# Gate transposes and logits of a mixture of experts moved into the state loop of the layer before it

## The chip, the cores and the metric

The kernel runs on one core of one Trainium2 chip, in one launch. The metric is the device time of one execution in microseconds (us). The engines named here are TensorE (PE in the profile, its weight loads PEld), VectorE (DVE), ScalarE (ACT), GpSimd (POOL) and SyncE (SP, which issues most of the DMAs).

## The reference

Four blocks follow one another, each with a residual and a layer norm, on x of 8 batches x 512 tokens x 256 features, all fp32:

```python
x = _layernorm(x + _L0_attn_ref(x, ...))    # Mamba block, 512 channels, 16 states
x = _layernorm(x + _L0_ffn_ref(x, ...))     # 8 experts, top-1 routing
x = _layernorm(x + _L1_attn_ref(x, ...))    # a second Mamba block
x = _layernorm(x + _L1_ffn_ref(x, ...))     # butterfly feed-forward
...
def _L0_ffn_ref(x, Wg, bg, W1, b1, W2, b2):
    gate_logits = jnp.einsum('btd,de->bte', x, Wg) + bg
    gate_scores = jax.nn.softmax(gate_logits, axis=-1)
    top1_idx = jnp.argmax(gate_scores, axis=-1)
    ...
```

A Mamba block projects x to u and z, runs a causal convolution over u, and scans a state of 16 values per channel along the 512 tokens: h = exp(delta A) h + delta B u, y = C h. Then y is gated with z and projected back. The change concerns the gate logits of the expert block: x, normalised after the first Mamba block, times Wg of 256 x 8.

## The kernel before

x stays in SBUF as 128 partitions x 32 row tiles x 256; a batch is four row tiles (TT = 4). Every engine runs its own instruction list: mamba(0), experts(), mamba(1), last_layer(). The lists are tied by semaphores alone, so the order within an engine is the order in the code.

**The state loop.** `mamba(lay)` runs over 8 batches (B) of 32 steps (STEPS). A step takes one chunk of 128 channel and state pairs. ScalarE makes its decays into `ring` (`decays`, L790 and L792), POOL its input terms (`input_terms`, L562), VectorE scans them (`scan`, L1319) and multiplies with C into `prod` (`read_out`, L1329; POOL does every fourth at L574). TensorE sums four steps' products into a bank of `y` (`state_sum`, L1083 and L1087), five steps behind, and VectorE gates a finished bank of `y` with z (`gate`, L1336) and signals y_free. `ring` has two slots, so ScalarE can be two steps ahead at the most.

**What runs beside it.** While batch g runs, the front part of batch g+1 and the back part of batch g-1 are put between the steps by tables written out by hand: PE_AT, ACT_AT, DVE_AT and POOL_AT name the step behind which each piece stands in the list of its engine. On TensorE these are the z projections (Z, L1049, steps 0 and 2), the transposes of x (T, L972, step 4), the input projections (X, L1012, steps 6 and 11), the convolutions (conv, L1023, steps 8, 9, 13, 14) and the output projection (out, L1064, from step 21). On ScalarE they are the copies out of PSUM that go with them: xT at step 6 (L704), xs at 8 and 13 (L736), the convolution's output at 10, 11, 15, 16 (L743). ScalarE normalises the batch before at step 31 (L800). Within a step an engine's own step work comes first. Of the eight PSUM banks `ring` takes four, `y` two and `pj` two; the pieces beside the loop go through `pj`.

**Behind layer one.** The last batch ends with its state sum, gate product, output projection, residual (L1345), statistics (L1351) and, on VectorE, `norm_apply` (L1362), which raises norm_done to 8. TensorE's `experts()` then makes the gate logits of all eight batches: SP copies a batch's rows to `g_rows` (L397) as soon as it is normalised and one of two slots is free, `gate_T` transposes them (L1151), ScalarE copies the columns to `g_cols` (L871), `gate_logits` multiplies with gate_w into one bank (L1160). SP then issues the loads for the butterfly weights and for layer two (L442 to L450). When all logits are there, VectorE runs the routing (L1436 to L1484), POOL scatters the rows to their experts with 32 indirect DMAs (L623), and the expert tiles begin.

Of the kernel before, what the change touches and what calls it, by code (L numbers as in the profile page):

```python
# [5 lines left out]
ALU = mybir.AluOpType  # L6
# [10 lines left out]
def build(nc, hbm, out):  # L17
    P = 128
# [3 lines left out]
    C = DI // P  # L22
# [20 lines left out]
    with ctx:  # L43
# [31 lines left out]
        zero_row = sb("zero_row", [P, 1, D])  # L75

# [33 lines left out]
        with ExitStack() as own:  # L110
# [30 lines left out]
            with ExitStack() as prep:  # L141
                def sb3(name, shape, dt=FP32):
                    return prep.enter_context(nc.sbuf_tensor(name, shape, dt))
                DA = D + 1
                bf_w = sb3("bf_w", [P, 2, 4 * F // 2])
                bf_m = sb3("bf_m", [P, 2, F])
                bf_t = sb3("bf_t", [P, 2, F])
                far_w = sb3("far_w", [P, 2, FAR, FB // 2, 4])
                w_exp = sb3("w_exp", [P, FB, DA])
                va = sb3("va", [P, FB, DA])  # L150
                vb = sb3("vb", [P, FB, DA])
                far_t = sb3("far_t", [P, 2, FB // 2, DA])
                m_T = sb3("m_T", [P, FB, P])

                gate_w = sb3("gate_w", [P, K, E])
                gate_b = sb3("gate_b", [P, 1, E])
                g_rows = sb3("g_rows", [P, 2, TT, D])
                g_cols = sb3("g_cols", [P, 2, K, L])
# [55 lines left out]
        g_loaded = [sem("g_loaded0"), sem("g_loaded1")]  # L214
        g_rows_free, g_cols_free = sem("g_rows_free"), sem("g_cols_free")
        gT_ps, gT_sb = sem("gT_ps"), sem("gT_sb")
        route, gate_exp, picked, ranked, routed = (sem("route"), sem("gate_exp"), sem("picked"), sem("ranked"),
# [36 lines left out]

        W_DMAS = 3 + Q
# [11 lines left out]
        EARLY = 4  # L267

# [33 lines left out]
        def _(sp):  # L302
# [88 lines left out]
            def load_gate_rows():  # L391

                with sp.Fori(0, B // 2) as h:
                    for s in range(2):
                        ge_alone(sp, norm_done, 2 * h + s + 1)
                        sp.wait_ge(g_rows_free, 2 * h + s + 1)
                        sp.dma_start(g_rows[:, s, :, :].rearrange("p i d -> p (i d)"),  # L397
                                     batch_rows(2 * h + s)).then_inc(g_loaded[s], 16)

# [34 lines left out]
            def experts():  # L434
                sp.wait_ge(y_summed, GROUPS * B)
                for dst, src in (
                    (gate_w[:, :, :], hbm["gate_w"].rearrange("(k p) e -> p k e", p=P)),
                    (gate_b[:, 0, :], hbm["gate_b"].broadcast_to([P, E])),
                ):
                    sp.dma_start(dst, src).then_inc(gate_loaded, 16)  # L440
                load_gate_rows()
# [46 lines left out]
            sp.dma_start(x[:, TT:NT, :], rows[:, TT:NT, :]).then_inc(x_loaded, 16)  # L488
            state_rows(0)
# [210 lines left out]
        def _(act):  # L700
# [102 lines left out]

            def mamba(lay):
# [23 lines left out]
                for b in range(B):  # L828
                    g = b + lay * B
                    for s in range(STEPS):  # L830
# [27 lines left out]
                        if b and s == ACT_AT["norm"]:  # L858
                            normalise(b - 1, norm_no("mamba", lay, b - 1))
                        if lay and s == ACT_AT["expert"] and b + EARLY < B:  # L860
                            normalise(b + EARLY, norm_no("expert", 0, b + EARLY))

            def experts():

                with act.Fori(0, B // 2) as h:
                    for s in range(2):
                        p = 2 * h + s
                        act.wait_ge(g_cols_free, p + 1)
                        for k in range(K):
                            act.wait_ge(gT_ps, K * p + k + 1)  # L870
                            nc.scalar.activation(g_cols[:, s, k, :], banks[2 * s + k][:, :], ACT.Copy  # L871
                                                 ).then_inc(gT_sb, 1)
# [87 lines left out]
        def _(pe):  # L960
# [109 lines left out]
            def state_sum(g, n):  # L1070
# [5 lines left out]
                if j == 0:  # L1076
                    ge(pe, y_free, C * g + c - 1)
                    pe.wait_ge(skip_made, C * (g // B + 1))
                    pe.wait_ge(u_ready, g + 1)
                    pe.wait_ge(stack_made, Q - 1)  # L1080
                    for q in range(Q):
                        rows = slice(DL * q, DL * (q + 1))
                        nc.tensor.matmul(y[rows, c % 2, :], skip[rows, c, :], half(u, g)[rows, c, :],  # L1083
                                         start=True, stop=False, tile_position=(DL * q, DL * q))
# [5 lines left out]
                m.then_inc(y_summed, 1)  # L1090

            def mamba(lay):
# [12 lines left out]
                for b in range(B):  # L1105
                    g = b + lay * B
                    for s in range(STEPS):
# [21 lines left out]
                        if b:  # L1129
                            for i in range(TT):  # L1130
                                if s == PE_AT["out"][i]:
                                    project(g - 1, i)
                state_sum(g, GROUPS - 1)
                for i in range(TT):
                    project(g, i)
                if lay == 1:
# [4 lines left out]
            def experts():  # L1141
                pe.wait_ge(y_free, C * B)
                pe.sem_inc(g_rows_free, 2)
                pe.sem_inc(g_cols_free, 2)
                pe.wait_ge(gate_loaded, 32)

                def gate_T(s, h):
                    pe.wait_ge(g_loaded[s], 16 * (h + 1))
                    for k in range(K):
                        for i in range(TT):  # L1150
                            t = nc.tensor.transpose(banks[2 * s + k][:, i * P:(i + 1) * P],  # L1151
                                                    g_rows[:, s, i, k * P:(k + 1) * P], ident[:, :])
                        t.then_inc(gT_ps, 1)

                def gate_logits(p, s):
                    pe.wait_ge(gT_sb, K * (p + 1))
                    pe.sem_inc(g_rows_free, 1)
                    for i in range(TT):
                        for k in range(K):
                            m = nc.tensor.matmul(banks[4][:, bass.ds((p * TT + i) * E, E)],  # L1160
                                                 g_cols[:, s, k, i * P:(i + 1) * P], gate_w[:, k, :],
                                                 start=(k == 0), stop=(k == K - 1))
                    m.then_inc(g_cols_free, 1)

                gate_T(0, 0)
                with pe.Fori(0, B // 2 - 1) as h:
                    gate_T(1, h)
                    gate_logits(2 * h, 0)
                    gate_T(0, h + 1)
                    gate_logits(2 * h + 1, 1)  # L1170
                gate_T(1, B // 2 - 1)
                gate_logits(B - 2, 0)
                gate_logits(B - 1, 1)

# [137 lines left out]
        def _(dve):  # L1312
# [109 lines left out]
            def experts():  # L1422
                step = [0]

                def link(i):
# [7 lines left out]
                dve.wait_ge(g_cols_free, B + 2)  # L1433
                dve.wait_ge(moe_const, 8)
                te = [P, NT, E]
                link(V.tensor_tensor(out=lg[:, :, :], in0=banks[4][:, 0:NT * E].rearrange("p (t e) -> p t e", e=E),  # L1436
                                     in1=gate_b[:, :, :].broadcast_to(te), op=ALU.add))
# [192 lines left out]
```

## Time and profile before

| | us |
|---|---|
| median of 3 runs | 2652.03 (2646.77 to 2652.27) |
| profiled execution | 2649.07 |
| its span, first to last instruction | 2647.3 |
| DVE busy | 1886.6 (71%) |
| POOL busy | 1875.2 (71%) |
| PE busy | 1841.1 (70%) |
| ACT busy | 1314.2 (50%) |

The program has four stages, and no engine is busy in all of them: the state loops of the two layers keep DVE and POOL at 90% or more, the experts and the last block keep PE there. The shares of the whole span say little. A stage must be read by itself, and between two stages the one wait that ends last.

### The profile page before, as it was taken

The page shows a single profiled execution, that of the slowest core. Times are in us where ns is not written, and L with a number is a line of the kernel's source. Part 1 is how long each engine was busy: PE and PEld are TensorE (multiplying, and loading weights), DVE is VectorE, ACT ScalarE, POOL GpSimd, SP SyncE. Part 2 cuts the span into 40 slices and gives each one's busy share as a digit, 9 for nine tenths or more (in the row PEclk, how much of TensorE's full clock was granted, in tenths as well). Part 3 has the DMA queues.
Part 4 walks back from the last instruction along what each step waited for, and adds up shares of the span by engine and source line. Part 5 has one row for each costly group of instructions (what it writes and reads, how often), then busy time and mean ns, then how long its engine had stood idle before and what let it go on. Part 6 is the DMA issues. An engine that isn't in the chain of part 4 may idle for free. (4 is left out here: it accounts for less than half of the span.)

```text
span 2647.3 us, 27814 instructions
## 1 busy us (share of the span) xinstructions
PE 1841.1 (70%) x8664; PEld 895.7 (34%) x8664; DVE 1886.6 (71%) x1471; ACT 1314.2 (50%) x2446; POOL 1875.2 (71%) x1018
## 2 busy tenths in 40 slices
PE   5667757667675371999996357676766767438998
PEld 2212212222221161888882112222122221114665
DVE  0999999999999924000032699999999999993222
ACT  3667566675665420222233364656667567542221
POOL 0999999999999906880002689999999999980000
PEclk8868878788787665999997678787888878769999
DMA  5763544535446134785632635354353544612000
GB/s 154 191 163 94 130 107 113 142 96 128 103 108 150 41 122 175 286 280 187 204 110 71 165 76 133 88 135 111 91 147 97 127 103 104 151 40 76 32 32 24
DMA packets 196863, 323.31 MB, mean 122 GB/s; under 512 B 32497, under 2 KB 84081, under 8 KB 194434
## 3 DMA queue, kind: packets, MB, share of 16 engines
q1 hardware_dynamic: 190498, 294.52, 41.6%
q0 software_dynamic: 6240, 27.27, 2.9%
q8 instruction: 60, 0.98, 0.2%
q14 instruction: 65, 0.53, 0.1%
HBM read 256.18 MB, written 57.15 MB: 118 GB/s over the span
## 5 line engine op out<-in xcount | busy, mean ns | idle before, releaser
L562 POOL TENSOR_TENSOR dbu<-du_rep,rows_bc 128x1024 f32<-128x1024 f32 x512 | 1193.3, 2358 | 117.5 <-DMA du_rep<-chunk_scratch 86.2
L1319 DVE TENSOR_TENSOR_SCAN ring<-ring,dbu 128x1024 f32<-128x1024 f32 x384 | 876.5, 2282 | 34.8 <-ACT ring L792 33.2
L792 ACT ACTIVATE ring<-delta_rep,a_neg 128x512 f32<-128x512 f32 (+1 forms) x1024 | 658.3, 674 | 1.2 <-issue 0.2
L1329 DVE TENSOR_TENSOR prod<-ring,rows_bc 128x1024 f32<-128x1024 f32 x384 | 469.9, 1224 | 13.2
L1087 PE MATMUL y<-prod,stack 128*32 128x512 f32 x2048 | 344.9, 806 | 185.5 <-DVE prod L1329 98.8
L790 ACT ACTIVATE ring<-zero_col 128x1 f32<-128x1 f32 x512 | 87.5, 171 | 654.8 <-DVE prod L1329 556.0
L574 POOL TENSOR_TENSOR prod<-dbu,rows_bc 128x1024 f32<-128x1024 f32 x128 | 301.7, 2357 | 28.6 <-DVE dbu L1319 28.6
L1319 DVE TENSOR_TENSOR_SCAN dbu<-ring,dbu 128x1024 f32<-128x1024 f32 x128 | 291.8, 2279 | 32.4 <-ACT ring L792 32.4
L1083 PE MATMUL y<-u,skip 32*32 32x512 f32 x512 | 100.5, 867 | 284.7 <-DVE prod L1329 260.0
L1496 DVE TENSOR_TENSOR yt<-pj,b 128x512 f32<-128x512 f32 x23 | 15.9, 691 | 330.4 <-PE pj L1212 330.4
L1087 PEld LDWEIGHTS y<-prod,stack 128*32 128x32 f32 x2048 | 67.0, 134 | 441.5 <-issue 268.2
L521 POOL TENSOR_SCALAR ve<-mv 128x4 f32<-128x4 f32 x32 | 7.3, 227 | 292.8 <-DVE mv L1355 291.6
L1049 PE MATMUL pj<-xT,w_in 128*128 128x512 f32 x256 | 147.6, 729 | 91.6 <-ACT yz L774 87.1
L1023 PE MATMUL pj<-xs,taps 32*32 32x509 f32 (+3 forms) x1792 | 200.3, 589 | 6.7 <-ACT xs L736 6.6
L1212 PE MATMUL pj<-w,hid 128*128 128x256 f32 x736 | 162.7, 379 | 0.0
L544 POOL TENSOR_TENSOR taps<-stack,conv_w 128x512 f32<-128x512 f32 x2 | 2.1, 1046 | 216.3 <-DMA y_sorted<-yt 209.9
L1212 PEld LDWEIGHTS pj<-w,hid 128*128 128x128 f32 x736 | 138.1, 190 | 17.9
L1039 PE MATMUL pj<-xd_row,w_dt 16*128 16x512 f32 (+1 forms) x112 | 87.0, 917 | 80.2 <-ACT delta L760 51.5
L1012 PE MATMUL pj<-xT,w_in 128*128 128x512 f32 x224 | 115.0, 661 | 29.0 <-ACT xT L704 29.0
L1083 PEld LDWEIGHTS y<-u,skip 32*32 32x32 f32 x512 | 11.7, 122 | 344.8 <-DVE prod L1329 294.4
L1561 DVE TENSOR_TENSOR x<-x,pj 128x512 f32 x16 | 11.0, 687 | 162.6 <-PE pj L1291 162.6
L1049 PEld LDWEIGHTS pj<-xT,w_in 128*128 128x128 f32 x256 | 57.4, 236 | 199.2 <-ACT yz L774 112.5
(178 smaller groups left out, 2635.7 us busy)
## 6 DMA issues: line engine op xcount, KB each, us to landing
delta_rep<-chunk_scratch SPq DMA_DIRECT2D x256, 256.0 KB, 4.4
du_rep<-chunk_scratch SPq DMA_DIRECT2D x256, 256.0 KB, 7.2
w<-in_W SPq DMA_DIRECT2D x46, 1024.0 KB, 5.8
rows_bc<-xdbl_scratch SPq DMA_DIRECT2D x256, 128.0 KB, 2.8
chunk_scratch<-delta SPq DMA_DIRECT2D x64, 256.0 KB, 2.2
chunk_scratch<-du SPq DMA_DIRECT2D x64, 256.0 KB, 2.8
bf_w<-in_up_w POOLq DMA_DIRECT2D x7, 1024.0 KB, 7.6
bf_w<-in_down_w POOLq DMA_DIRECT2D x7, 1024.0 KB, 6.9
```

The costliest lines, as they stand in the source:

```text
L562: nc.gpsimd.tensor_tensor(out=dbu[:, t % DBU, :, :], in0=du_rep[:, c % 2, i:i + 1, :].broadcast_to([P, 2, L]), in1=rows_bc[:, 0, 2 * j:2 * ...
L574: nc.gpsimd.tensor_tensor(out=prod[:, t % PRODS, :, :], in0=dbu[:, t % DBU, :, :], in1=rows_bc[:, 1, 2 * j:2 * j + 2, :], op=ALU.mult).the ...
L790: nc.scalar.activation(ring[:, s % 2, 1, 0:1], zero_col[:, :], ACT.Copy)
L792: a = nc.scalar.activation(ring[:, s % 2, i, i:L], delta_rep[:, c % 2, q, i:L], ACT.Exp, scale=a_neg[:, c, q, 2 * j + i:2 * j + i + 1])
L1012: i = nc.tensor.matmul(pj[:, c % 2, :], w_in[:, k, c * P:(c + 1) * P], xT[:, k, :], start=(k == 0), stop=(k == K - 1))
L1023: i = nc.tensor.matmul(pj[rows, c % 2, k:L], taps[rows, c, PAD - k, :], xs[rows, c % 2, 0:L - k], start=(k == 0), stop=(k == PAD), tile_po ...
L1049: i = nc.tensor.matmul(pj[:, c % 2, :], w_in[:, k, DI + c * P:DI + (c + 1) * P], xT[:, k, :], start=(k == 0), stop=(k == K - 1))
L1083: nc.tensor.matmul(y[rows, c % 2, :], skip[rows, c, :], half(u, g)[rows, c, :], start=True, stop=False, tile_position=(DL * q, DL * q))
L1087: m = nc.tensor.matmul(y[DL * q:DL * (q + 1), c % 2, :], stack[:, :], prod[:, (Q * n + q) % PRODS, i, :], start=False, stop=(j == PAIRS - ...
L1212: m = nc.tensor.matmul(banks[6 + s][:, r * D:(r + 1) * D], hid[:, f, r * P:(r + 1) * P], w2[:, s, f, :], start=(f == 0), stop=(f == FB - 1))
L1319: nc.vector.tensor_tensor_scan(out=term if by_pool(t) else decay, data0=decay, data1=term, initial=0.0, op0=ALU.mult, op1=ALU.add).then_in ...
L1329: nc.vector.tensor_tensor(out=prod[:, s % PRODS, :, :], in0=ring[:, s % 2, :, :], in1=rows_bc[:, 1, 2 * j:2 * j + 2, :], op=ALU.mult).then ...
```

## The change

For batch b - 2, while batch b of layer one runs (b from 2 on), TensorE transposes the normalised rows straight from x into the second bank of `y`, one half of the features at step 5 and one at step 7, and makes the logits in the same bank at step 9. ScalarE copies the columns out at steps 6 and 8 and the logits at step 10. The logits of all batches gather in `zero_row`, whose zeros have been read by then. The state sum that next needs the second bank of `y` waits for ScalarE's copy (lg_sb). Batches 6 and 7 are done at the end of the layer, batch 6 in the first bank of `y` around the last state sum and the output projection, batch 7 in `pj` and the second bank of `y`. The row loads, their two slots and the gate stage of `experts()` go; the loads of gate_w and gate_b move to the start of the program, and SP waits for the last normalisation before it goes on to its list of loads.

The core of the diff:

```diff
+        g_cols = yg[:, :, :].rearrange("p i d -> p (i d)").rearrange("p (k l) -> p k l", l=L)
+        logits = zero_row[:, :, :].rearrange("p o (t e) -> p (o t) e", e=E)
...
+        PE_AT["gate"], ACT_AT["gate"] = (5, 7, 9), (6, 8, 10)
...
             def experts():
                 sp.wait_ge(y_summed, GROUPS * B)
-                for dst, src in (
-                    (gate_w[:, :, :], hbm["gate_w"].rearrange("(k p) e -> p k e", p=P)),
-                    (gate_b[:, 0, :], hbm["gate_b"].broadcast_to([P, E])),
-                ):
-                    sp.dma_start(dst, src).then_inc(gate_loaded, 16)
-                load_gate_rows()
+                sp.wait_ge(norm_done, B)
...
+            def gate_columns(b, k, bank):
+
+                act.wait_ge(gT_ps, K * b + k + 1)
+                nc.scalar.activation(g_cols[:, k, :], bank, ACT.Copy).then_inc(gT_sb, 1)
+
+            def gate_out(b, bank):
+
+                act.wait_ge(lg_ps, b + 1)
+                act.wait_ge(sorted_zeroed, 16)
+                nc.scalar.activation(logits[:, b * TT:(b + 1) * TT, :],
+                                     bank[:, 0:TT * E].rearrange("p (t e) -> p t e", e=E), ACT.Copy).then_inc(lg_sb, 1)
...
+                        if not lay and b >= 2:
+                            for k in range(K):
+                                if s == ACT_AT["gate"][k]:
+                                    gate_columns(b - 2, k, y[:, 1, :])
+                            if s == ACT_AT["gate"][K]:
+                                gate_out(b - 2, y[:, 1, :])
...
+                if not lay:
+                    for b in (B - 2, B - 1):
+                        for k in range(K):
+                            gate_columns(b, k, y[:, 0, :] if b < B - 1 else pj[:, k, :])
+                        gate_out(b, y[:, b % 2, :])
...
                 if j == 0:
                     ge(pe, y_free, C * g + c - 1)
+                    if c == 1 and 2 <= g < B:
+                        pe.wait_ge(lg_sb, g - 1)
...
+            def gate_T(b, k, bank):
+
+                pe.wait_ge(norm_done, b + 1)
+                ge(pe, gT_sb, K * b + k if k else 0)
+                for i in range(TT):
+                    t = nc.tensor.transpose(bank[:, i * P:(i + 1) * P], x[:, b * TT + i, k * P:(k + 1) * P],
+                                            ident[:, :])
+                t.then_inc(gT_ps, 1)
+
+            def gate_logits(b, bank):
+
+                pe.wait_ge(gate_loaded, 32)
+                pe.wait_ge(gT_sb, K * (b + 1))
+                for i in range(TT):
+                    for k in range(K):
+                        m = nc.tensor.matmul(bank[:, i * E:(i + 1) * E], g_cols[:, k, i * P:(i + 1) * P],
+                                             gate_w[:, k, :], start=(k == 0), stop=(k == K - 1))
+                m.then_inc(lg_ps, 1)
...
+                        if not lay and b >= 2:
+                            for k in range(K):
+                                if s == PE_AT["gate"][k]:
+                                    pe.wait_ge(y_free, C * g)
+                                    gate_T(b - 2, k, y[:, 1, :])
+                            if s == PE_AT["gate"][K]:
+                                gate_logits(b - 2, y[:, 1, :])
+                if not lay:
+                    pe.wait_ge(y_free, C * g + C - 1)
+                    gate_T(B - 2, 0, y[:, 0, :])
                 state_sum(g, GROUPS - 1)
+                if not lay:
+                    gate_T(B - 2, 1, y[:, 0, :])
                 for i in range(TT):
                     project(g, i)
+                if not lay:
+                    gate_logits(B - 2, y[:, 0, :])
+                    for k in range(K):
+                        pe.wait_ge(res_done, 2 * B)
+                        gate_T(B - 1, k, pj[:, k, :])
+                    gate_logits(B - 1, y[:, 1, :])
...
-                dve.wait_ge(g_cols_free, B + 2)
+                dve.wait_ge(lg_sb, B)
+                dve.wait_ge(gate_loaded, 32)
...
-                link(V.tensor_tensor(out=lg[:, :, :], in0=banks[4][:, 0:NT * E].rearrange("p (t e) -> p t e", e=E),
-                                     in1=gate_b[:, :, :].broadcast_to(te), op=ALU.add))
+                link(V.tensor_tensor(out=lg[:, :, :], in0=logits, in1=gate_b[:, :, :].broadcast_to(te),
+                                     op=ALU.add))
```

## Rows read from the trace of the kernel before

**Rows 1.** Busy by window, batch 4: us, then PE, PEld, DVE, ACT, POOL, clock, DMA, GB/s

```profile
500.58:609.80 109.22, 75.77 (x376) 25.26 (x376) 104.99 (x70) 71.48 (x131) 103.47 (x52) 0.81 0.48 117
```

**Rows 2.** Waits of VectorE, batch 2 to the layer's end: us in total, times, longest

```profile
DVE dbu L1319 <- ACT ring L792: 15.5, 6, 3.0
```

**Rows 3.** Timeline of VectorE behind layer one: start, us, instruction, idle before and releaser

```profile
952.26 1.38 DVE L1362 TENSOR_SCALAR x<-x,mv,rstd 128x256 f32<-128x256 f32 x4 [1.47 <-POOL rstd L522]
986.80 0.42 DVE L1436 TENSOR_TENSOR lg<-y,gate_b 128x256 f32<-128x256 f32 x1 [33.16 <-PE y L1160]
```

**Rows 4.** Timeline of TensorE behind layer one, batches in pairs of transposes and logits

```profile
950.07 1.95 PE L1160 MATMUL y<-gate_w,g_cols 128*128 128x8 f32 x16
953.59 1.48 PE L1151 MATMUL ring<-ident,g_rows 128*128 128x128 f32 x8 [1.57 <-DMA g_rows<-x]
954.86 3.42 PE L1160 MATMUL y<-gate_w,g_cols 128*128 128x8 f32 x16
958.13 1.95 PE L1151 MATMUL ring<-ident,g_rows 128*128 128x128 f32 x8
```

**Rows 5.** Timeline of ScalarE in the same stretch, the column copies

```profile
954.29 0.60 ACT L871 ACTIVATE g_cols<-ring 128x512 f32<-128x512 f32 x1 [3.54 <-PE ring L1151]
...
959.26 0.60 ACT L871 ACTIVATE g_cols<-ring 128x512 f32<-128x512 f32 x1 [3.56 <-PE ring L1151]
```

**Rows 6.** Timeline of SP's queue behind layer one: first and last of its loads

```profile
972.04 0.43 SPq L448 DMA_DIRECT2D far_w<-in_up_w  x1
...
983.39 4.48 SPq L322 DMA_DIRECT2D a_log<-in_L_A_log  x4
```

**Rows 7.** Timeline of POOL, the first of 32 scatters

```profile
999.37 1.45 POOL L623 DMA_INDIRECT x_sorted<-x,dest  x1 [44.32 <-DVEq L1485]
```

**Rows 8.** Timeline of TensorE in batch 4, steps 6 to 11

```profile
520.94 5.24 PE L1012 MATMUL pj<-xT,w_in 128*128 128x512 f32 x8 [3.53 <-ACT xT L704]
526.19 3.63 PE L1023 MATMUL pj<-xs,taps 32*32 32x512 f32 x32
...
531.60 3.63 PE L1023 MATMUL pj<-xs,taps 32*32 32x512 f32 x32
535.16 3.70 PE L1012 MATMUL pj<-xT,w_in 128*128 128x512 f32 x8
```

**Rows 9.** Timeline of ScalarE in batch 4: decays of steps 7, 9 (its first piece) and 11

```profile
520.87 1.29 ACT L792 ACTIVATE ring<-delta_rep,a_neg 128x512 f32<-128x512 f32 x2
...
527.60 0.17 ACT L790 ACTIVATE ring<-zero_col 128x1 f32<-128x1 f32 x1 [0.79 <-DVE prod L1329]
...
533.37 1.28 ACT L792 ACTIVATE ring<-delta_rep,a_neg 128x512 f32<-128x512 f32 x2
```

**Rows 10.** Timeline of VectorE in batch 4: scans of steps 7 and 11

```profile
523.96 2.29 DVE L1319 TENSOR_TENSOR_SCAN ring<-ring,dbu 128x1024 f32<-128x1024 f32 x1
...
536.53 2.29 DVE L1319 TENSOR_TENSOR_SCAN ring<-ring,dbu 128x1024 f32<-128x1024 f32 x1
```

**Rows 11.** Timelines: TensorE in batch 6 and in batch 7, VectorE's step 11 of batch 7

```profile
739.82 3.70 PE L1012 MATMUL pj<-xT,w_in 128*128 128x512 f32 x8 [2.24 <-ACT xT L704]
745.07 3.63 PE L1023 MATMUL pj<-xs,taps 32*32 32x512 f32 x32 [1.55 <-ACT xs L736]
...
835.61 6.62 PE L1049 MATMUL pj<-xT,w_in 128*128 128x512 f32 x8 [1.82 <-ACT yz L774]
...
856.01 3.64 PE L1087 MATMUL y<-prod,stack 128*32 128x512 f32 x16 [10.38 <-POOL prod L574]
...
864.86 2.29 DVE L1319 TENSOR_TENSOR_SCAN ring<-ring,dbu 128x1024 f32<-128x1024 f32 x1
```

**Rows 12.** Busy by window: projection and second convolution of batch 4, logits behind layer one

```profile
520.90:526.20 5.30, 5.25 (x10) 2.12 (x11) 5.27 (x3) 3.17 (x7) 5.30 (x3) 0.70 0.56 145
...
531.60:535.20 3.60, 3.60 (x37) 0.95 (x33) 3.60 (x2) 2.86 (x6) 3.60 (x3) 1.00 0.14 27
...
955.00:960.00 5.00, 5.00 (x27) 5.00 (x25) 0.00 (x0) 1.19 (x2) 0.04 (x1) 0.50 0.52 210
```

More of the change, by code:

```diff
@@ L75, in build @@
         zero_row = sb("zero_row", [P, 1, D])
+        gate_w = sb("gate_w", [P, K, E])
+        gate_b = sb("gate_b", [P, 1, E])
         up_b = sb("up_b", [P, FB])
@@ L153, in build @@
                 m_T = sb3("m_T", [P, FB, P])
[L155 to L158, printed above, removed]
         with ExitStack() as own:
@@ L213, in build @@
         gate_loaded, moe_const = sem("gate_loaded"), sem("moe_const")
-        g_loaded = [sem("g_loaded0"), sem("g_loaded1")]
-        g_rows_free, g_cols_free = sem("g_rows_free"), sem("g_cols_free")
         gT_ps, gT_sb = sem("gT_ps"), sem("gT_sb")
+        lg_ps, lg_sb = sem("lg_ps"), sem("lg_sb")
         route, gate_exp, picked, ranked, routed = (sem("route"), sem("gate_exp"), sem("picked"), sem("ranked"),
@@ L389, in batch_rows @@
                 return x[:, bass.ds(p * TT, TT), :].rearrange("p i d -> p (i d)")
[L391 to L398, printed above, removed]
             def load_rows(j, s):
@@ L488, in _ @@
             sp.dma_start(x[:, TT:NT, :], rows[:, TT:NT, :]).then_inc(x_loaded, 16)
+            for dst, src in (
+                (gate_w[:, :, :], hbm["gate_w"].rearrange("(k p) e -> p k e", p=P)),
+                (gate_b[:, 0, :], hbm["gate_b"].broadcast_to([P, E])),
+            ):
+                sp.dma_start(dst, src).then_inc(gate_loaded, 16)
             state_rows(0)
@@ L859, in mamba @@
                             normalise(b - 1, norm_no("mamba", lay, b - 1))
+                        if not lay and b >= 2:
[4 more added lines that the diff above has]
+                                gate_out(b - 2, y[:, 1, :])
                         if lay and s == ACT_AT["expert"] and b + EARLY < B:
                             normalise(b + EARLY, norm_no("expert", 0, b + EARLY))
-            def experts():
[L865 to L872, printed above, removed]
+                if not lay:
[3 more added lines that the diff above has]
+                        gate_out(b, y[:, b % 2, :])
+            def experts():
                 act.wait_ge(route, 3)
@@ L1142, in experts @@
                 pe.wait_ge(y_free, C * B)
[L1143 to L1173, printed above, removed]
                 pe.wait_ge(moe_const, 8)
```

## The prediction

> **What bounds the kernel now.** I read the profile in four steps. First the busy time by batch of layer one. In a middle batch VectorE is busy 104.99 of 109.22 us, TensorE 75.77 and ScalarE 71.48 [rows 1]: VectorE's scans and products set the pace of the state loop, and whatever makes VectorE wait there is paid in full. Second, VectorE's waits from the third batch to the end of the layer. One kind counts: it waits for a ScalarE decay, 15.5 us in six places, 3.0 at the longest [rows 2]. These lie at ScalarE's table loads and large activations behind step 16, they are tied to the step and not to the clock on the wall, and so they absorb no delay that comes earlier in the batch. Third, the timeline behind the last batch. The last normalisation ends at 953.64 (952.26 + 1.38), and the first operation of the routing starts at 986.80, with VectorE idle for 33.16 us before it, released by the gate matmuls [rows 3]. In between TensorE, ScalarE and SP carry eight batches through transposes, column copies and logits, and nothing else of the program needs that time. Then the routing releases the scatter of POOL, which had waited 44.32 us [rows 7]: this whole stretch is serial. Fourth, the timeline of TensorE, ScalarE and VectorE around steps 5 to 12 of a middle batch [rows 8 to 10], because the gate work of six batches goes there.
>
> **What the end of the layer gains.** Behind the last normalisation only the last batch is left: four transposes, a copy, four transposes, a copy, eight logit matmuls (16 in the trace), a copy out. Eight transposes take 1.95 at the half clock (0.50 granted [rows 12]), so four take 0.98; the copy of such a first half starts 1.13 behind them (958.13 to 959.26), which leaves 0.15 for the signal [rows 4, 5]. In the batch before, at the higher clock, the same distance is 0.70 (953.59 to 954.29), so four take 0.55. A copy takes 0.60 [rows 5]. The logits take 1.95 in one batch and 3.42 in the others [rows 4]. The small copy out, 128x32, lies between the 128x1 copy at 0.17 [rows 9] and the 128x512 at 0.60; I take 0.2, near the first. For six hand-overs I count 0.1 each, below that 0.15, as most don't come from TensorE. The fast sum is 0.55 + 0.60 + 0.55 + 0.60 + 1.95 + 0.20 + 0.60 = 5.1, the slow one 0.98 + 0.60 + 0.98 + 0.60 + 3.42 + 0.20 + 0.60 = 7.4. TensorE will have been idle for some three us ahead of it, so I take 6.5, nearer to the slow end. The stretch falls from 33.16 to 6.5: **26.7 us**, between 25.8 and 28.1.
>
> What could hold the new end back? The second last batch: its first transposes wait for its normalisation and run in TensorE's idle time ahead of the final state sum; the second ones stand between that sum and the projection, at most 0.98. The projection waits for VectorE's last gate product there anyway, so I charge 0.2. Its logits follow the projection and end near 950, ahead of 953.64. POOL makes its eight short constants from the same signal as before, alongside. SP's list of loads now starts at the last normalisation and not behind eight row loads: 953.7 instead of 972.04; it takes 15.83 us (972.04 to 987.87) [rows 6] and so ends near 969.6, before the routing, some 11.5 us after its start, releases the expert loads near 971.5. Behind that all goes on as before, so much earlier. The two gate loads go to the start of the program, behind x, on a queue that then waits for the first state rows; I price them at nothing, with at most one us if the queue were full. The end gains 26.7 - 0.2 = **26.5 us**.
>
> **What the loop loses.** In each of batches 2 to 7 TensorE gets four transposes at step 5, four at step 7 and the logits at step 9; ScalarE gets a column copy at steps 6 and 8 and the copy out at step 10. I follow batch 4.
> - Step 5: TensorE was idle for 3.53 us ahead of the next input projection [rows 8], and four transposes fit. ScalarE copies them behind the xT copies, so the decays of step 7 (520.87 + 1.29 = 522.16) end 0.6 later, at 522.8; their scan starts at 523.96 [rows 9, 10]. Nothing.
> - Step 7: TensorE's four transposes come behind the projection that ends at 526.18 and ahead of the convolution at 526.19 [rows 8]. They push it by 0.55 (0.98 at the half clock). ScalarE's second copy, 0.60, fits the 0.79 of idle time ahead of the decays of step 9 [rows 9]. If it didn't, the decays have about a us before their scan.
> - Step 10: this is the wait that costs. The copy out stands in ScalarE's queue ahead of the decays of step 11, and waits for logits that stand in TensorE's queue behind the state sum and the whole second convolution of step 9. That convolution runs from 531.60 to 535.16, where the next projection starts [rows 8]. Logits put there end at 535.16 + 1.95 = 537.11 at the granted clock of that stretch, 1.00 [rows 12]. The signal (0.15), the copy (0.20) and a hand-over (0.05) make it 537.5. The decays start 0.11 ahead of their first large instruction and end 1.39 later (before: 533.26 to 534.65) [rows 9], so now at 538.9, and the scan of step 11 waits for them instead of starting at 536.53 [rows 10]: a stall of **2.35 us**, or 2.9 with the 0.55 of step 7.
>
> The pattern of these rows is that of all five batches that prepare another one and make logits (2 to 6). Behind the stall ScalarE is ahead again by one step, and all later work is tied to the steps, so nothing gives it back. Whether step 7 costs its 0.55 depends on the input projection: in batch 4 it takes 5.24 at a granted clock of 0.70, after 3.53 us of idle time [rows 8, 12]; in batch 6, after 2.24, it takes 3.70, and TensorE then waits 1.55 for ScalarE ahead of the convolution, so that transposes there cost nothing [rows 11]. Both lengths are in the trace, so I take 2.6 for each of five batches, **13.0 us**. The bounds are 2.3 and, with logits and transposes at the half clock (+1.47 and +0.43), 4.8: 11.5 to 24. Batch 7 prepares no further batch: its state sum of step 9 ends at 859.65 (856.01 + 3.64), slow logits end at 863.07, and 1.8 later the decays of step 11 are ready, at 864.9; the scan is at 864.86 [rows 11]. So 0, at most 0.2.
>
> One rule bears on the 2.6. The Trainium skill, page "TensorE: Matmul & The Clock Gate", section "What's actually happening", says that the slow clock is the engine's resting state and that activity releases it. By that the transposes of step 5, which shorten the idle time ahead of the projection from 3.53 to some 3.0, could leave it at 2.4 GHz, and the loop would lose 5 x 2.35 = 11.8 instead of 13.0; the two lengths of the projection [rows 8, 11] agree with it. Without it the loss is 4 x 2.9 + 2.35 = 14.0.
>
> **The sum.** -26.5 + 13.0 = -13.5. The profiled execution took 2649.07 us (its span of 2647.3 and 1.8 around it), so 2635.6 by it. It lies 3.0 below the median of the three runs, 2652.03, and inside their spread; by the median it would be 2638.5. I forecast **2638**.
>
> **The rivals.**
> - *The stall is hidden.* The logits slip into a gap, ScalarE's copy out finds them done, and the loop keeps its 109.22 us per batch. Then -26.5: 2625. For it: TensorE is busy only 75.77 us of a batch [rows 1]. Against it: from 520.94 to 538.86 it has no gap [rows 8], and the order of both queues is fixed. 8%.
> - *The stall is larger, some 4.5 to 6 us per batch*, through logits and transposes at the half clock, and through changes between the 32-row tiles of the convolution and full matmuls, which no row of before prices. Loss 22 to 30: about 2648 to 2656, mostly within 0.2%. For it: the logits of all batches but one took 3.42 at the end [rows 4]. Against it: the clock is 1.00 ahead of the place [rows 12]. 12%.
> - *Slower.* The added waits of TensorE for ScalarE in steps 7 and 9 leave it at the half clock from the projection to the logits. Prices at that clock: projection 6.62 (the same shape) and state sum 3.64 [rows 11], transposes 0.98, logits 3.42 [rows 4], and the two convolutions at least their 3.63 each [rows 8]. From 520.94 they end at 542.86 instead of 537.11: a stall of 2.35 + 5.75 = 8.1, five times 40.5, net +14.0: 2666. From a stall of 6.4, (26.5 + 5.3) / 5, it is slower than before by over 0.2%. For it: the projection is at 0.70 already. Against it: the clock is back at 1.00 by the second convolution [rows 12]. 6%.
> - That the change doesn't do what it says is hardly possible: only the last batch's logits are made behind the last normalisation, whatever else happens. I give it nothing.
>
> **How the numbers follow.** Forecast 74%, hidden stall 8%, larger stall 12%, slower 6%. About 0.2%, some 5.3 us, is what a measurement of this kernel can tell from no change. The forecast's own bounds: a gain of 24.8 to 28.1 and a loss of 11.5 to 24 give 2635 to 2651 from the median, and the runs reach 5 below the median. With the hidden stall's lower end the range is 2626 to 2651. Faster: 74 + 8 + 1 of the larger stall = 83%; same 11%; slower 6%.
>
> **What would show it.** The VectorE idle time ahead of the first routing operation should be 5 to 7 us instead of 33.2. VectorE should show a new wait for ScalarE's decays of step 11, 2.3 to 2.9 us, five times, in batches 2 to 6, and ScalarE a wait for the logits ahead of its copy out. The input projection's length (5.2 or 3.7) tells whether step 7 costs. Expert stage and layer two should keep their lengths. Wrong would be: no such wait (then 2625), a wait above 6 us, or a scatter that starts less than 20 us before the old distance from the last normalisation.

## The result and the profile after

The changed kernel takes **2638.38 us** (median of 8 runs, 2634.78 to 2642.76); the kernel before, run beside it, takes 2652.15 (8 runs, 2646.77 to 2655.11). The ratio is 0.9953, 95% interval 0.9943 to 0.9962: 13.8 us less. The forecast was 2638, and 13.5 less. The profiled execution took 2638.61, 2636.8 of them span.

The page of the changed kernel: its span, then line, engine, operation, shape and count | busy us, mean ns | idle time of the engine ahead, and what ended it.

```profile
span 2636.8 us, 27727 instructions
...
L1334 DVE TENSOR_TENSOR_SCAN ring<-ring,dbu 128x1024 f32<-128x1024 f32 x384 | 876.7, 2283 | 49.8 <-ACT ring L785 48.2
```

The scans lost 49.8 us to waits, and 48.2 of these ended with ScalarE's decays. Where these lie in layer one is told by the waits of VectorE and of ScalarE, from batch 2 to the layer's end (us in total, times, longest):

```profile
DVE dbu L1334 <- ACT ring L785: 15.5, 6, 3.0
DVE ring L1334 <- ACT ring L785: 14.5, 11, 2.5
```

```profile
ACT zero_row L806 <- PE y L1117: 25.3, 6, 4.6
```

The first line is that of [rows 2], 15.5 in six places, unchanged. The second is new: before, the same wait took 2.1 in total and never more than 0.4. The third is its cause: ScalarE waits in six batches for the logits, with the copy out at the head of its queue.

**The end of the layer.** Timelines of the changed kernel (start, us, instruction, idle ahead and its releaser), VectorE first, then TensorE and ScalarE:

```profile
967.33 1.38 DVE L1377 TENSOR_SCALAR x<-x,mv,rstd 128x256 f32<-128x256 f32 x4 [1.47 <-POOL rstd L515]
976.41 0.43 DVE L1452 TENSOR_TENSOR lg<-zero_row,gate_b 128x256 f32<-128x256 f32 x1 [7.70 <-ACT zero_row L806]
```

```profile
968.86 1.09 PE L1107 MATMUL pj<-ident,x 128*128 128x128 f32 x4 [3.89 <-DVE x L1377]
970.72 1.09 PE L1107 MATMUL pj<-ident,x 128*128 128x128 f32 x4 [0.78 <-ACT yg L800]
972.59 3.56 PE L1117 MATMUL y<-gate_w,yg 128*128 128x8 f32 x16 [0.78 <-ACT yg L800]
```

```profile
969.98 0.60 ACT L800 ACTIVATE yg<-pj 128x512 f32<-128x512 f32 x1 [4.78 <-PE pj L1107]
971.85 0.60 ACT L800 ACTIVATE yg<-pj 128x512 f32<-128x512 f32 x1 [1.27 <-PE pj L1107]
976.18 0.20 ACT L806 ACTIVATE zero_row<-y 128x32 f32<-128x32 f32 x1 [3.74 <-PE y L1117]
```

VectorE's idle time ahead of the routing is 7.70 in place of 33.16 [rows 3]: **25.5 us** gained. The 7.70 are 1.09 + 0.60 + 1.09 + 0.60 + 3.56 + 0.20 = 7.14, and 0.56 for six hand-overs. The granted clock of this stretch:

```profile
968.80:976.20 7.40, 5.74 (x24) 4.92 (x24) 0.00 (x0) 1.21 (x3) 1.24 (x8) 0.50 0.84 185
```

**The loop.** Batch 4 on TensorE, ScalarE and VectorE, the place of [rows 8 to 10]:

```profile
524.41 0.66 PE L1107 MATMUL y<-ident,x 128*128 128x128 f32 x4
527.80 5.40 PE L1020 MATMUL pj<-xT,w_in 128*128 128x512 f32 x8 [2.73 <-ACT xT L697]
533.03 0.60 PE L1107 MATMUL y<-ident,x 128*128 128x128 f32 x4
533.57 3.63 PE L1031 MATMUL pj<-xs,taps 32*32 32x512 f32 x32
537.12 1.92 PE L1097 MATMUL y<-prod,stack 128*32 128x512 f32 x16
538.98 3.63 PE L1031 MATMUL pj<-xs,taps 32*32 32x512 f32 x32
542.53 1.95 PE L1117 MATMUL y<-gate_w,yg 128*128 128x8 f32 x16
```

```profile
544.52 0.20 ACT L806 ACTIVATE zero_row<-y 128x32 f32<-128x32 f32 x1 [4.59 <-PE y L1117]
544.71 1.29 ACT L785 ACTIVATE ring<-delta_rep,a_neg 128x512 f32<-128x512 f32 x2
```

```profile
546.03 2.30 DVE L1334 TENSOR_TENSOR_SCAN ring<-ring,dbu 128x1024 f32<-128x1024 f32 x1 [2.55 <-ACT ring L785]
```

Read it from below: the scan of step 11 waits 2.55 for the decays, these stand behind the copy out, and the copy waits for logits that follow the whole second convolution. The five waits of batches 2 to 6 are 2.04, 2.51, 2.55, 2.55 and 2.04, 11.7 us in sum. Batch 7 has one of 0.80. The two short ones lie where the input projection was fast, as in batch 6:

```profile
752.00 3.70 PE L1020 MATMUL pj<-xT,w_in 128*128 128x512 f32 x8 [2.94 <-ACT xT L697]
755.53 0.60 PE L1107 MATMUL y<-ident,x 128*128 128x128 f32 x4
757.25 3.62 PE L1031 MATMUL pj<-xs,taps 32*32 32x512 f32 x32 [1.12 <-ACT xs L729]
```

There TensorE waits 1.12 for ScalarE ahead of the convolution, and the transposes lie in that wait. In batch 4 they stand between the projection and the convolution and are paid.

A stall costs some 0.1 us more than its wait, as a scan that waits for nothing starts that much ahead of the end of the product before it (536.53 against 536.61 in batch 4 before). What the loop lost in all is read between two scans: from that of step 24 in batch 1 to that of step 17 in batch 7 it takes 643.28 us (256.85 to 900.13), before 630.21 (254.71 to 884.92). That is **13.1 us**, 12.2 of it in batches 2 to 6 and 0.9 in batch 7.

The terms give -25.5 + 13.1 = -12.4. Behind the routing's first operation the trace has 2636.8 - 976.41 = 1660.4 us, before 2647.3 - 986.80 = 1660.5: nothing comes or goes there. The two profiled executions stand only 10.4 apart (2649.07 and 2638.61). The other 2 lie in the first two batches (256.85 is 2.14 behind 254.71), and a second trace of the kernel before tells below what they are.

### The profile page after: what moved, and what is told of

Read it like the earlier page. It is cut to its first block and busy times, and to the rows that moved or that the text cites. A ratio compares the mean times of both kernels' runs of the same rounds, so it can differ in the third digit from the quotient of the medians.

```text
span 2636.8 us, 27727 instructions
## 1 busy us (share of the span) xinstructions
PE 1838.1 (70%) x8664; PEld 886.4 (34%) x8664; DVE 1884.5 (71%) x1471; ACT 1313.1 (50%) x2454; POOL 1875.5 (71%) x1018
## 5 line engine op out<-in xcount | busy, mean ns | idle before, releaser
L1334 DVE TENSOR_TENSOR_SCAN ring<-ring,dbu 128x1024 f32<-128x1024 f32 x384 | 876.7, 2283 | 49.8 <-ACT ring L785 48.2
L1093 PE MATMUL y<-u,skip 32*32 32x512 f32 x512 | 105.9, 911 | 283.1 <-DVE prod L1344 251.3
```

Source lines behind the costliest of these rows:

```text
L1334: nc.vector.tensor_tensor_scan(out=term if by_pool(t) else decay, data0=decay, data1=term, initial=0.0, op0=ALU.mult, op1=ALU.add).then_in ...
```

## The experiments

Each was run beside the kernel before, which took 2650.65 (median of 13 runs) with the first four and 2650.81 (7 runs) with the rest.

**The copy out after the decays.** If the stall comes from the place of the copy in ScalarE's queue, it goes when the decays of step 11 stand ahead of it.

```diff
-        PE_AT["gate"], ACT_AT["gate"] = (5, 7, 9), (6, 8, 10)
+        PE_AT["gate"], ACT_AT["gate"] = (5, 7, 9), (6, 8, 12)
```

> ScalarE's copy out of the logits moves from step 10 to step 12, behind the decays of step 12; TensorE's order is unchanged. Theory A (the loop loses because the copy out holds back the decays of step 11 while it waits for TensorE's queue): the logits have ended by then, the waits of VectorE for the decays of step 11 (11.7 us in five batches, 0.8 in batch 7) go, about 2626 us. Rival B (the loop loses by the added transposes, matmuls and copies themselves, wherever they wait): no gain, about 2638 us.

This kernel (late_out) takes 2624.38 us (4 runs, 2622.74 to 2625.86), ratio 0.9902, 0.9885 to 0.9918: 14.0 less than the changed kernel, or 13.5 by the two ratios. VectorE's waits from batch 2 on:

```profile
DVE dbu L1334 <- ACT ring L785: 15.5, 6, 3.0
...
DVE ring L1334 <- ACT ring L785: 2.0, 5, 0.4
```

The wait for the decays of step 11 is gone (2.0 in total, 0.4 at most, as before the change), though TensorE does the same work in the same order. Theory A holds: the stall was ScalarE's queue. The Trainium skill, page "PSUM — Partial Sum Buffer", section "Engine vs sequencer instructions", says that the queues of ScalarE, VectorE and GpSimd are strictly first in, first out. The traces agree: in the changed kernel ScalarE stood idle for 4.59 us ahead of the copy, with the decays behind it; in this one the same decays wait 0.20 for a scan and for nothing else, and the copy runs behind the next ones:

```profile
536.03 0.17 ACT L783 ACTIVATE ring<-zero_col 128x1 f32<-128x1 f32 x1 [0.20 <-DVE dbu L1334]
...
540.81 0.17 ACT L806 ACTIVATE zero_row<-y 128x32 f32<-128x32 f32 x1
```

**The logits one step earlier.** The other way to take the wait away: the copy stays at step 10, the logits move from step 9 to step 8, ahead of the state sum and the second convolution.

```diff
-        PE_AT["gate"], ACT_AT["gate"] = (5, 7, 9), (6, 8, 10)
+        PE_AT["gate"], ACT_AT["gate"] = (5, 7, 8), (6, 8, 10)
```

> TensorE makes the logits at step 8, behind the first convolution, instead of at step 9 behind the second; ScalarE's order is unchanged, the copy out stays at step 10. A: the logits end about 5.5 us earlier, before ScalarE comes to the copy out; the second convolution ends 1.95 later, which the decays of step 12 can just bear (about 0.2 us of slack): no wait at step 11, 0 to 0.3 us per batch at step 12, 2626 to 2628 us. B: about 2638 us.

2624.88 (4 runs, 2622.78 to 2626.57), ratio 0.9902, 0.9885 to 0.9918, equal to the last. TensorE and ScalarE in batch 4:

```profile
523.08 3.70 PE L1020 MATMUL pj<-xT,w_in 128*128 128x512 f32 x8 [2.94 <-ACT xT L697]
528.32 3.63 PE L1031 MATMUL pj<-xs,taps 32*32 32x512 f32 x32 [1.11 <-ACT xs L729]
531.88 1.95 PE L1117 MATMUL y<-gate_w,yg 128*128 128x8 f32 x16
```

```profile
535.10 0.18 ACT L806 ACTIVATE zero_row<-y 128x32 f32<-128x32 f32 x1
535.39 0.17 ACT L783 ACTIVATE ring<-zero_col 128x1 f32<-128x1 f32 x1
```

The logits are done at 533.83 and the copy starts at 535.10 with nothing to wait for. The same logits, now ahead of TensorE's other work, cost nothing, and the wait at step 12 that was thought possible didn't come: TensorE has the slack, VectorE and its decays have not.

**The logits twice.** If the stall follows the length of the logits one to one, doubling them adds their length to each. The third argument makes `gate_logits` go through its matmuls twice.

```diff
-                                gate_logits(b - 2, y[:, 1, :])
+                                gate_logits(b - 2, y[:, 1, :], 2)
```

> In the loop TensorE makes each batch's logits twice, 16 matmuls more per batch (32 rows in the trace instead of 16); the end of the layer is unchanged. A: the wait at step 11 grows by the full 1.95 us in batches 2 to 6 and by about 3.5 in batch 7: 13.3 more, about 2652 us. B (TensorE's added work is hidden in its idle time, the loss comes from ScalarE's three added copies): no change, about 2638 us.

2648.29 (10 runs, 2643.5 to 2654.28), ratio 0.9993, 0.9982 to 1.0004. TensorE and VectorE in batch 4:

```profile
546.86 3.74 PE L1117 MATMUL y<-gate_w,yg 128*128 128x8 f32 x32
```

```profile
552.15 2.30 DVE L1334 TENSOR_TENSOR_SCAN ring<-ring,dbu 128x1024 f32<-128x1024 f32 x1 [4.09 <-ACT ring L785]
```

The five stalls are 3.83, 4.57, 4.09, 3.83 and 4.38, in sum 20.7, so 1.8 more for the mean batch; the logits became 3.74 - 1.95 = 1.8 longer. One to one in the mean, as expected; the single batches grew by 1.3 to 2.3, as here the input projection was fast (3.70) in batches 2 and 5, in the changed kernel in 2 and 6. Batch 7 missed: its stall grew from 0.80 to 0.93 and not by 3.5, as its 32 logits took 4.37 in all and not twice 3.58. Stalls grew by 9.1 us, the time by 9.9.

**No gate work in the loop.** The gate work of batches 0 to 5 is left out, and what remains is the end of the layer.

```diff
-                        if not lay and b >= 2:
-                            for k in range(K):
-                                if s == PE_AT["gate"][k]:
-                                    pe.wait_ge(y_free, C * g)
-                                    gate_T(b - 2, k, y[:, 1, :])
-                            if s == PE_AT["gate"][K]:
-                                gate_logits(b - 2, y[:, 1, :])
```

(and the same on ScalarE, with the counts of the waits that are left)

> Leaves out the gate work of batches 0 to 5 (transposes, copies, logits; their logits stay zero, so their tokens are routed by the bias alone); the last two batches at the end are as changed. A: the loop is as it was before the change, about 12.5 us less, the same as with the late copy out: 2626 us. If the added work costs something besides the wait, it is faster than the late copy out by that: each copy of 0.6 us paid in full in six batches would be 7 us, 2619 us.

2622.95 (4 runs, 2621.16 to 2624.95), ratio 0.9892, 0.9876 to 0.9909. It lies 1.4 below the kernel with the copy out at step 12 and 1.9 below that with early logits; the three intervals overlap. These totals hold an expert stage with other routing; the loop alone can be compared by its trace, between the two scans used above. First the kernel before, then this one:

```profile
254.71 2.30 DVE L1319 TENSOR_TENSOR_SCAN ring<-ring,dbu 128x1024 f32<-128x1024 f32 x1 [0.63 <-ACT ring L792]
...
884.92 2.29 DVE L1319 TENSOR_TENSOR_SCAN dbu<-ring,dbu 128x1024 f32<-128x1024 f32 x1 [0.48 <-ACT ring L792]
```

```profile
257.34 2.30 DVE L1319 TENSOR_TENSOR_SCAN ring<-ring,dbu 128x1024 f32<-128x1024 f32 x1 [0.66 <-ACT ring L785]
...
887.56 2.29 DVE L1319 TENSOR_TENSOR_SCAN dbu<-ring,dbu 128x1024 f32<-128x1024 f32 x1 [0.48 <-ACT ring L785]
```

That is 630.21 before and 630.22 here. With the copy out at step 12 it is 630.18 (257.51 to 887.69), with early logits 630.17 (256.88 to 887.05), in the changed kernel 643.28. So the added work itself, 48 transposes, the logits and 18 copies of six batches, costs the loop less than 0.1 us once no queue waits for it, and all of the 13.1 comes from the wait.

**The end of the layer: order.** The last batch's second transposes go to a bank of their own, and needn't wait for the copy of the first. In this kernel the loads of gate_w and gate_b also move, from the program's start to behind the loads of batch 0.

```diff
             def gate_T(b, k, bank):
 
                 pe.wait_ge(norm_done, b + 1)
-                ge(pe, gT_sb, K * b + k if k else 0)
+                if b < B - 1:
+                    ge(pe, gT_sb, K * b + k if k else 0)
```

> The changed kernel with two edits: the second pair of transposes of the last batch doesn't wait for the copy of the first, and gate_w and gate_b are loaded after batch 0's loads in place of at the start. First edit: gap 7.70 falls to 6.0 to 6.6 with transposes and logits as slow as they were (1.09, 3.56). Second edit: if the early loads cost the 0.85 us by which the first scan began later and the larger stall of batch 1 (4.29 against 2.99), the first scan begins at 66.6 and that stall is 3.0, another 2 us less, about 2635; if those differ from execution to execution, the first scan stays at 67 to 68 and the total is about 2637. Stalls at step 11 unchanged.

2635.89 (4 runs, 2633.07 to 2638.61), ratio 0.9945, 0.9928 to 0.9961. TensorE and VectorE at the end of the layer:

```profile
968.62 1.94 PE L1108 MATMUL pj<-ident,x 128*128 128x128 f32 x8 [3.89 <-DVE x L1378]
971.34 3.56 PE L1118 MATMUL y<-gate_w,yg 128*128 128x8 f32 x16 [0.78 <-ACT yg L800]
```

```profile
975.17 0.43 DVE L1453 TENSOR_TENSOR lg<-zero_row,gate_b 128x256 f32<-128x256 f32 x1 [6.69 <-ACT zero_row L806]
```

The idle time fell from 7.70 to 6.69, a little less than expected: the order of the transposes was worth 1.0, at the same half clock (0.50 from 968.6 to 975.0).

**The end of the layer: clock.** The same order (the loads of the gate at the start again), and 28 transposes of the identity, which nothing reads, in TensorE's idle time ahead of the last batch.

```diff
                     gate_logits(B - 2, y[:, 0, :])
+                    for n in range(WARM):
+                        nc.tensor.transpose(ring[:, 0, 0, (n % TT) * P:(n % TT + 1) * P], ident[:, :], ident[:, :])
```

> The changed kernel with the end of the layer alone altered: the second pair of transposes of the last batch doesn't wait for the copy of the first, and 28 transposes of the identity, whose results are used by nothing, fill TensorE's idle time between the logits of batch 6 and the transposes of the last batch. Theory (the end of 7.70 us is long because TensorE stood idle for 3.9 us and works at half clock): transposes of 0.55 to 0.66, logits of 1.95, gap 4 to 4.5, time 3.2 to 3.7 below the changed kernel's, 2634 to 2635; stalls at step 11 as they were (2.0 to 2.55, five of them). Rival (the clock stays down whatever fills the gap, and only the order of the transposes counts): logits stay at 3.4 to 3.6, gap 6 to 6.6, time 1.1 to 1.7 lower, about 2637.

2635.82 (4 runs, 2631.3 to 2636.81), ratio 0.994, 0.9923 to 0.9957. TensorE, VectorE and the busy time by window (the clock stands third from the end):

```profile
964.73 3.26 PE L1182 MATMUL ring<-ident 128*128 128x128 f32 x28
968.76 1.07 PE L1109 MATMUL pj<-ident,x 128*128 128x128 f32 x8 [0.78 <-DVE x L1381]
970.66 1.92 PE L1119 MATMUL y<-gate_w,yg 128*128 128x8 f32 x16 [0.83 <-ACT yg L801]
```

```profile
972.84 0.42 DVE L1456 TENSOR_TENSOR lg<-zero_row,gate_b 128x256 f32<-128x256 f32 x1 [4.23 <-ACT zero_row L807]
```

```profile
968.70:972.60 3.90, 2.99 (x24) 2.72 (x24) 0.00 (x0) 1.09 (x2) 1.25 (x8) 1.00 0.59 39
```

TensorE's idle time fell from 3.89 to 0.78, the clock is 1.00 in place of 0.50, eight transposes take 1.07 in place of 1.94 and the logits 1.92 in place of 3.56. The idle time of VectorE is 4.23: another 2.5, and that is the clock's share. In the totals this can't be seen: 2635.82 and 2635.89 are the same, and the interval overlaps that of the changed kernel. The profiles show it stay as far as the experts, whose first transposes start 62.46 behind the routing's first operation (62.26 in the changed kernel). Behind the routing's first operation the profiled executions last between 1656 and 1662 us, whatever the kernel, which is more than the 3.5 us at stake.

**All of it.** The copy out at step 12, both edits of the end, and the later loads.

> The change with three edits: the copy out of a batch's logits stands after the decays' second half of step 11 on ScalarE (as in late_out), the second pair of transposes of the last batch no longer waits for the copy of the first, and 28 transposes of the identity, whose results are used by nothing, stand on TensorE between the logits of batch 6 and the transposes of the last batch; gate_w and gate_b are loaded after batch 0's loads. If the 7.70 us between the last norm and the routing are the two-trip order plus a slow clock: gap 4 to 4.5 us, so 3.2 to 3.7 less than late_out, about 2621. If the clock isn't raised by filling TensorE's idle time: gap 6 to 6.6 and about 2623. Rival: the rest of the span varies by itself by some 2 us, and the end of the layer doesn't show in the total.

2622.57 (4 runs, 2620.97 to 2624.82), ratio 0.9894, 0.9877 to 0.991: below the kernel before and the changed one, with VectorE idle for 4.23 at the end of the layer and no stall at step 11. Against late_out (0.9902) it isn't told apart by the total.

**The kernel before once more.** A second trace, for the 2 us in the first batches.

> The kernel before once more, for a second trace. If the later first scan (67.39 against 66.55) and the larger stall of batch 1 (4.29 against 2.99) are the change's doing, this trace shows 66.5 and 3.0 again; if they differ from execution to execution, one of the two moves by about as much here. The time should be 2649 to 2653.

One execution, 2654.28. Its VectorE at the first scan of the layer, at the stall of batch 0 and at the last normalisation:

```profile
68.09 2.30 DVE L1319 TENSOR_TENSOR_SCAN ring<-ring,dbu 128x1024 f32<-128x1024 f32 x1 [12.91 <-ACT ring L792]
126.05 2.29 DVE L1319 TENSOR_TENSOR_SCAN dbu<-ring,dbu 128x1024 f32<-128x1024 f32 x1 [4.12 <-ACT ring L792]
...
957.18 1.38 DVE L1362 TENSOR_SCALAR x<-x,mv,rstd 128x256 f32<-128x256 f32 x4 [1.47 <-POOL rstd L522]
```

In the first trace of the same kernel the first two of these lines are those below, and the third stands at 952.26 [rows 3]:

```profile
66.55 2.30 DVE L1319 TENSOR_TENSOR_SCAN ring<-ring,dbu 128x1024 f32<-128x1024 f32 x1 [12.99 <-ACT ring L792]
...
123.38 2.29 DVE L1319 TENSOR_TENSOR_SCAN dbu<-ring,dbu 128x1024 f32<-128x1024 f32 x1 [2.99 <-ACT ring L792]
```

Two executions of one kernel end the layer 4.9 us apart: 2.7 of it in batch 0, from the later first scan and the longer stall, and 2.3 behind the scans of batch 7. The changed kernel's 2.1, from its first scan (67.39) and a long stall (4.29, in batch 1, where no gate work stands yet), are less than these 2.7. One of the first two batches has a stall of 4.1 to 4.6 in every trace but the first of the kernel before. With the gate's loads at the start the first scan came at 66.65 (the kernel with the filled idle time), with the later loads at 67.22, and there too batch 1 had a long stall, 4.36. So these microseconds differ from execution to execution, and no cost of the change is shown there.

## Why the prediction came out as it did

- **The end of the layer, 26.5 forecast, 25.5 measured.** The mechanism was right, and the failing step is "TensorE will have been idle for some three us ahead of it, so I take 6.5, nearer to the slow end". It was idle for 3.89, and the whole stretch ran at half clock, so the slow sum was the one to take. That sum, 7.4, was itself 0.3 low: four transposes behind an idle time took 1.09 and not half of the 1.95 for eight, and the logits 3.56 and not 3.42. The copy out took the 0.20 assumed. The 0.2 charged for batch 6's transposes ahead of the projection weren't lost: from the scan of step 17 in batch 7 to the last normalisation's end it is 68.6 us, 68.7 before. The loads on SP now start at 968.79 and end beside the routing, and the experts begin 62.26 us behind it (62.31 before): the forecast that they don't matter held.
- **The loop, 13.0 forecast, 13.1 measured.** Step 10's wait is there, in the batches named, for the reason named, and the queue edit took all of it away. Its size: a wait of 2.04, so a scan 2.1 later, where 2.35 was forecast, as the way from the logits' end to the scan took 1.55 (544.48 to 546.03) where the forecast had 1.79 (535.16 + 1.95 to 538.9); the copy started 0.04 behind the logits, and 0.15 stood there for the signal. Step 7's transposes add 0.5 where the projection is slow and nothing where it is fast, as worked out (0.55 and nothing). The five batches lost 12.2 and not 13.0, and what they fell short by, batch 7 added: that the sum came out is luck.
- **Batch 7, "0, at most 0.2", measured 0.80.** This step failed. It took over the end of the state sum from before; now that sum began at 871.36, 1.0 later than before against the time at which the scan of step 11 was due, 0.6 of it as POOL had waited 2.17 for a transfer (1.59 before), and the logits behind it were slow, 3.58, as the forecast had them. There was no slack for either. In the kernel with the filled idle time the logits took 1.95 there, and the stall was gone.
- **The rule of the Trainium skill on the projection.** The page "TensorE: Matmul & The Clock Gate" of the Trainium skill (section "What's actually happening") has the slow clock as resting state, which activity lifts. The filled idle time at the end agrees (0.50 to 1.00). What was drawn from it for the loop, that transposes at step 5 keep the projection fast in every batch, fell: it took 5.36 to 5.40 in batches 3 to 5 of the changed kernel and 3.70 in batches 2 and 6. That the five batches lost 12.2, near the 11.8 by that rule, is chance: with every projection fast they would have lost 5 x 2.1 = 10.7.
- **The rivals.** The hidden stall would have been late_out's time, 2624.4: the estimate of 2625 for it (2625.5 by its own terms) was good, the event wasn't there. The larger stall of 4.5 us or more wasn't there; even doubled logits made it 4.1 in the mean (2648.3). The slow clock from projection to logits didn't come: the second convolution took its 3.63 and the logits 1.95 in batch 4.
- **The sum.** -13.5 forecast, -12.4 by the terms, -13.8 by the medians. The miss of 1.0 at the end stays in the terms; the 0.9 of batch 7 were made good by the 0.8 that the five batches lost less. That the medians came within 0.3 of the forecast is partly luck, as executions of the changed kernel alone lie 8 us apart (2634.78 to 2642.76).

## What to carry to other kernels

Work moved into a loop is priced by queue position first: the same logits and copy cost 13 us or nothing, depending on whether a copy that waits for a late result stands ahead of work that the pacing engine needs. Only where it does so does the length count, and then in full. Put the instruction that waits behind the ones that are due, or its producer earlier on an engine with slack. Price a short tail behind a TensorE that was idle (here for 3.89 us) at the half clock, and look whether something harmless can fill the idle time.

## What was not expected

The length of the idle time ahead doesn't settle the clock of what follows. Ahead of the input projection TensorE was idle for 2.94 us in batch 6 of the changed kernel and in batch 4 of the kernel with early logits, and took 3.70 in both; in batches 3 and 5 of the changed kernel it was idle for the same 2.94 and took 5.36 and 5.40. Nor does the place in the code settle it: with the same loop, batch 5's took 5.40 in the changed kernel and 3.70 in that with the filled idle time, and batch 2's 3.70 and 5.20. What does settle it, no run here shows. Windows of the changed kernel, batch 4 (idle for 2.73 ahead) and batch 6:

```profile
527.80:533.00 5.20, 5.20 (x8) 2.17 (x9) 5.17 (x3) 3.62 (x8) 5.20 (x4) 0.67 0.48 114
752.00:755.60 3.60, 3.60 (x9) 1.64 (x10) 3.56 (x3) 2.12 (x6) 3.60 (x3) 1.00 0.18 44
```

Also, two traces of one and the same kernel put the layer's end 4.9 us apart; a difference of a few us between two profiles is no term of a sum until it is found at an instruction that the change touches.
